# Scattering routed tokens batch by batch into expert regions, in a macaron block of two MoE FFNs around RWKV-6 attention

**Profile.** How to read it: one execution, slowest core, us unless ns; L and a number is a source line. 1 busy time by engine, 2 the same in 40 slices (tenths; PEclk the granted TensorE clock), 3 DMA queues, 4 the chain that set the end, 5 groups by cost and what they waited for, 6 DMA issues and landing times. The chain is left out here.

```text
span 1183.1 us, 23314 instructions
## 1 busy us (share of the span) xinstructions
PE 972.6 (82%) x7476; PEld 803.3 (68%) x7477; DVE 815.3 (69%) x1756; ACT 410.9 (35%) x748; POOL 611.9 (52%) x774
## 2 busy tenths in 40 slices
PE   4634799999993589999999999996532799999995
PEld 3634699999993256675757667675422699999994
DVE  6766476777763447989898897975249276767774
ACT  1130334344440144262544535242122244344441
POOL 5452466666663604546383744533218266666663
PEclk9999999999997689999999999997565699999998
DMA  7940112111110010020202101010134112121110
GB/s 244 372 135 0 51 50 64 51 60 57 55 39 23 18 37 5 15 74 1 72 0 71 42 29 54 1 55 16 39 134 158 36 51 65 53 63 51 52 50 11
DMA packets 45835, 72.53 MB, mean 61 GB/s; under 512 B 7437, under 2 KB 32461, under 8 KB 45776
## 3 DMA queue, kind: packets, MB, share of 16 engines
q1 hardware_dynamic: 28368, 38.19, 9.3%
q0 software_dynamic: 8960, 25.18, 6.9%
q10 hardware_dynamic: 8448, 8.39, 2.1%
HBM read 48.15 MB, written 25.95 MB: 63 GB/s over the span
## 5 line engine op out<-in xcount | busy, mean ns | idle before, releaser
L695 PE MATMUL ps_y<-wo_high,hidden_t_high 128*128 128x256 f32 x560 | 162.7, 290 | 5.2 <-DVE hidden_t_low L626 5.2
L695 PE MATMUL ps_y<-wo_high,hidden_t_low 128*128 128x256 f32 x560 | 157.0, 280 | 0.0
L695 PE MATMUL ps_y<-wo_low,hidden_t_high 128*128 128x256 f32 x560 | 156.9, 280 | 0.0
L1115 POOL TENSOR_TENSOR x_mixed<-x_mixed,xn_t 128x512 f32<-128x512 f32 x80 | 111.1, 1420 | 39.7 <-DVE x_mixed L1238 39.7
L695 PE MATMUL ps_h<-w_high,xn_t_high 128*128 x280 | 117.9, 421 | 0.5 <-issue 0.5
L695 PE MATMUL ps_h<-w_low,xn_t_high 128*128 x280 | 111.5, 398 | 0.0
L695 PE MATMUL ps_h<-w_high,xn_t_low 128*128 x280 | 111.3, 398 | 0.0
L695 PEld LDWEIGHTS ps_y<-wo_high,hidden_t_high 128*128 128x128 f32 x560 | 105.7, 189 | 6.2 <-issue 6.2
L1132 POOL TENSOR_TENSOR y_rstd<-y_var,minus_half 128x16 f32<-128x16 f32 x8 | 23.7, 2966 | 165.6 <-DVE y_var L1282 165.6
L762 ACT ACTIVATE xn_t_high<-ps_xt 128x256 fp32r<-128x256 f32 x70 | 27.0, 385 | 236.3 <-PE ps_xt L705 236.3
L777 ACT ACTIVATE hidden_t_high<-ps_ht 128x512 fp32r<-128x512 f32 x140 | 76.3, 595 | 90.9 <-PE ps_ht L727 90.9
(11 more groups left out here) (202 smaller groups left out, 2322.8 us busy)
## 6 DMA issues: line engine op xcount, KB each, us to landing
stage<-in_L_ffn_W SPq DMA_DIRECT2D x8, 1024.0 KB, 10.4
rows_after_attention<-row_out SPq DMA_DIRECT2D x8, 1024.0 KB, 4.3
x_in<-in_L_attn_x SPq DMA_DIRECT2D x8, 512.0 KB, 4.5
rows_of_x<-xn ACTq DMA_DIRECT2D x8, 512.0 KB, 7.0
rows_of_x<-x_in ACTq DMA_DIRECT2D x8, 512.0 KB, 10.5
b<-in_L_ffn_b SPq DMA_DIRECT2D x8, 512.0 KB, 11.2
x_in<-after_ffn SPq DMA_DIRECT2D x8, 512.0 KB, 3.8
row_out<-after_ffn SPq DMA_DIRECT2D x8, 512.0 KB, 3.9
```

The costliest lines, as they stand in the source:

```text
L695: m = mm.matmul(out_, lhs, rhs, start=first and n == 0, stop=last and n == 3 * len(pairs) - 1)
L1115: g.tensor_tensor(xs[i][:, c, :], xs[i][:, c, :], xt[:, c, 1:T + 1], ALU.add).then_inc(s["xs_made"], 1)
```

**Starting point.**

| | before |
|---|---|
| median of 3 (lowest to highest), us | 1197.99 (1196.45 to 1201.87) |
| profiled execution: time, span, us | 1184.91, 1183.1 |
| mean granted TensorE clock | 0.927 |
| busy PE, DVE, ACT, POOL, us | 972.6, 815.3, 410.9, 611.9 |
| first expert product of FFN 1, of FFN 2, at us | 126.77, 930.69 |
| routing choices of the last batch done at us | 69.71, 877.26 |

**Computes.**

```python
def ffn(x, W_router, W1, b1, Wo, bo, gamma, beta):      # x: (4096, 256)
    expert = argmax(x @ W_router, -1)                   # W_router: (256, 4)
    h = gelu(einsum('th,ehi->tei', x, W1) + b1)         # W1: (4, 256, 1024)
    y = einsum('te,tei->ti', one_hot(expert), h) @ Wo + bo + x
    return layer_norm(y) * gamma + beta

x = x + 0.5 * ffn(layernorm(x), ...)                    # x: (8, 512, 256) float32
x = x + rwkv6_attention(layernorm(x), ...)
x = x + 0.5 * ffn(layernorm(x), ...)
```

**Modification.** Each expert gets a fixed region of 4224 rows in a DRAM tensor `rows_by_expert`. While routing goes on, a running count per expert gives each token of a batch its slot, and four indirect DMAs (128 rows each) write the batch's rows there, with the token's number in 16 extra columns. At the end 128 spare rows per expert fill the last tile, and a short table gives the first row and the expert of each of the 35 tiles. A tile of `ffn` is then a contiguous block, loaded by SP with a plain DMA; the index of the output scatter is read from the row. The weights are split once, during the first routing; the high parts stay in SBUF, the low parts (5 MB) are stored to DRAM during the first FFN and loaded again late in attention, whose buffers lie over them. The batch loop of the first routing is unrolled, and ScalarE instead of VectorE normalises there.

```diff
+def running_places(v, dve, sh, seq, hot_made, sums_made, carried):
+    dve.wait_ge(hot_made, seq + 1)
+    flat = lambda t: t[:].rearrange("p e t -> p (e t)")
+    v.tensor_tensor_scan(flat(sh.sums), flat(sh.go_on), flat(sh.hot), 0.0, ALU.mult, ALU.add).then_inc(sums_made, 1)
+    dve.wait_ge(sums_made, seq + 1)
+    v.tensor_copy(sh.hot[:, :, 0:1], sh.sums[:, :, TB:TB + 1]).then_inc(carried, 1)
+
+def count_places(mm, sh, out):
+    by_expert = out.rearrange("p (e t) -> p e t", e=E)
+    mm.matmul(by_expert, sh.before[:], sh.hot[:, :, 1:TB + 1], start=True, stop=False)
+    return mm.matmul(by_expert, sh.ones[:], sh.sums[:, :, 0:TB], start=False, stop=True)
+
+def tables(v, dve, sh, own, totals, spare_at, first_row, expert, spare_made, tabled):
...
+    v.tensor_scalar(spare_at[:], totals, sh.lane_id[:, 0:1], None, ALU.add).then_inc(spare_made, 1)
+    step(v.tensor_tensor(more[:], totals.unsqueeze(2).to_broadcast([P, E, NT]), sh.edge[:], ALU.is_gt))
+    step(v.tensor_reduce(tiles[:].unsqueeze(2), more[:], AX.X, ALU.add))
...
+def put(g, last_row, bucket, at, rows_):
+    return g.indirect_dma_start(out=bucket, out_offset=bass.IndirectOffsetOnAxis(ap=at, axis=0), in_=rows_,
+                                in_offset=None, bounds_check=last_row, oob_is_err=False)
 def choose_experts(...):
...
+                for b in range(B):
+                    sp.dma_start(rows[:, batch(b), 0:C], src_v[b]).then_inc(x_in[b], 16)
+                start_ffn_loads(sp, sh, d)
...
+                def scatter(b):
+                    pool.wait_ge(s["beta"], b + 1)
+                    pool.wait_ge(s["slots"], b + 1)
+                    for t in range(TB * b, TB * b + TB):
+                        put(g, last_row, bucket, slot_at[:, t:t + 1], rows[:, t, :]).then_inc(rows_made, 16)
...
+                for b in range(B + 2):
+                    if b < B:
+                        scale(b)
+                    if b > 1:
+                        scatter(b - 2)
+                    if b in LOW_BY_POOL:
+                        low(LOW_BY_POOL[b])
+                pool.wait_ge(s["spare"], 1)
+                for e in range(E):
+                    put(g, last_row, bucket, spare_at[:, e:e + 1], sh.spare_rows[:]).then_inc(rows_made, 16)
+                pool.wait_ge(rows_made, ROWS_STORED)
...
+                def slots(b):
+                    dve.wait_ge(s["ps_places"], b + 1)
+                    places = pp[b % 2][:, 0:E * TB].rearrange("p (e t) -> p e t", e=E)
+                    v.tensor_tensor(sh.products[:], places, sh.hot[:, :, 1:TB + 1], ALU.mult
+                                    ).then_inc(s["multiplied"], 1)
+                    dve.wait_ge(s["multiplied"], b + 1)
+                    v.tensor_reduce(sh.slot_f[:].unsqueeze(2), sh.products[:].rearrange("p e t -> p t e"), AX.X, ALU.add
+                                    ).then_inc(s["routed"], 1)
+                    dve.wait_ge(s["routed"], ROUTED * b + 5)
+                    v.tensor_scalar(slot_at[:, batch(b)], sh.slot_f[:], 0.0, None, ALU.add).then_inc(s["slots"], 1)
...
+LOW_BY_DVE = {4: 0, 6: 2, 8: 4}
+LOW_BY_POOL = {5: 1, 7: 3}
-def place_tokens(sh, onehot, index, expert, loads=None):
...
 def ffn(...):
+            @block.sync
+            def _(sp):
+                def gather(j, r):
+                    at_least(sp, s["scatter_at"], j - 3)
+                    at = sp.value_load(first_row[0:1, ds(j)], min_val=0, max_val=SPARE)
+                    sp.dma_start(row[r], bucket[ds(at, P), :]).then_inc(got_row[r], 16)
+                sp.wait_ge(rows_made, stored_rows)
+                for j in range(3):
+                    gather(j, j)
+                if also:
+                    also(sp)            
...
 def attention(...):
                 def step(i, a, b, c):
+                    if c:
+                        at_least(sp, rows_made, scattered(i - 1))
+                        sp.dma_start(xr, row(src_v[ds(i - 1)])).then_inc(res_got, 16)
...
-                    if c:
-                        upto(sp, "row_made", i)
-                        sp.dma_start(row(dst_v[ds(i - 1)]), whole[:]).then_inc(stored, 16)
-                    if b:
-                        at_least(sp, stored, 16 * i)
-                        upto(sp, "zn_made", i)
-                        sp.dma_start(xr, row(src_v[ds(i)])).then_inc(res_got, 16)
...
+                def scatter(seq):
+                    upto(pool, "row_made", seq + 1)
+                    upto(pool, "slots", seq + 1)
+                    g.tensor_tensor(paused[:], sh.lane[:, 0:1], sh.lane[:, 0:1], ALU.add)
+                    for t in range(TB):
+                        put(g, last_row, bucket, slot_at[:, t:t + 1], whole[:, t, :]).then_inc(rows_made, 16)
+                def low_back():
+                    last = B - 1
+                    bk.filled(pool, "r1", last)
+                    for e in range(E):
+                        part = slice(e * CC * I, (e + 1) * CC * I)
+                        g.dma_start(sh.low[:, part], low_kept_at[:, part].bitcast(F32R)).then_inc(sh.low_back, 16)
+                    bk.filled(pool, "v1", last)
+                    bk.filled(pool, "g1", last)
+                    g.dma_start(sh.low[:, WO_AT:WO_AT + LOW_WO], low_kept_at[:, LOW_W1:LOW_W1 + LOW_WO].bitcast(F32R)
+                                ).then_inc(sh.low_back, 16)
-                def step(i, a, b, c):
+                def step(i, a, b, c, d):  
+                    if d:
+                        scatter(i - 2)
+                    if isinstance(i, int) and i == B - 1:
+                        low_back()
                     if c:
                         group_normalise(i - 1)
...
                     if b:
                         keep_near(i)
+                    if d:
+                        slots(i - 2)
```

More of the change, by code:

```diff
@@ L27 @@
 NS = NT + E - 1
+RW = 2 * C + 16
+CAP = NTOK + P
+SPARE = E * CAP
 NONE = 2 * NTOK
@@ L61, in load_constants @@
     sh.before = sh.sb("before", [P, P])
-    sh.count = sh.sb("count", [P, P])
-    sh.token = sh.sb("token", [P, NT])
-    sh.steps = sh.sb("steps", [P, NS + 1])
+    sh.lane_id = sh.sb("lane_id", [P, NS])
+    sh.steps = sh.sb("steps", [P, NS])
+    sh.tile_row = sh.sb("tile_row", [P, NS])
+    sh.edge = sh.sb("edge", [P, E, NT])
+    sh.origin = sh.sb("origin", [P, E])
+    sh.go_on = sh.sb("go_on", [P, E, TB + 1])
+    sh.spare_rows = sh.sb("spare_rows", [P, RW])
+    sh.hot = sh.sb("onehot", [P, E, TB + 1])
+    sh.sums = sh.sb("running", [P, E, TB + 1])
+    sh.products = sh.sb("slot_products", [P, E, TB])
+    sh.slot_f = sh.sb("slot_float", [P, TB])
     sh.w_router = sh.sb("w_router", [P, CC, E])
@@ new lines, in _, with place_ffn_weights @@
+            g.memset(sh.go_on[:, :, 0:1], 0.0)
+            g.memset(sh.spare_rows[:, 2 * C:RW], float(NONE)).then_inc(ready, 1)
+            pool.wait_ge(ready, 1)
+LOW_W1 = E * CC * I
+LOW_WO = IC * C
+WO_AT = LOW_W1 + 8
+ARENA = WO_AT + LOW_WO + E * I
+def place_ffn_weights(sh):
+    sh.w1_high = sh.sb("w1_high", [P, E, CC, I], F32R)
+    sh.wo_high = sh.sb("wo_high", [P, IC, C], F32R)
+    with ExitStack() as once:
+        low = sh.low = sh.sb("low", [P, WO_AT + LOW_WO], F32R, ctx=once)
+    sh.arena = sh.sb("arena", [P, ARENA])
+    w1, wo, b1 = sh.arena[:, 0:LOW_W1], sh.arena[:, WO_AT:WO_AT + LOW_WO], sh.arena[:, ARENA - E * I:ARENA]
+    sh.w1 = w1.rearrange("p (e c i) -> p e c i", e=E, c=CC)
+    sh.wo = wo.rearrange("p (k n) -> p k n", n=C)
+    sh.w1_low = low[:, 0:LOW_W1].rearrange("p (e c i) -> p e c i", e=E, c=CC)
+    sh.wo_low = low[:, WO_AT:WO_AT + LOW_WO].rearrange("p (k n) -> p k n", n=C)
+    sh.b1 = b1.rearrange("p (e i) -> p e i", e=E)
+    sh.bo = sh.sb("bo", [P, C])
+    sh.gamma = sh.sb("gamma", [P, C])
@@ new lines, in count_places, with step @@
+def count_places(mm, sh, out):
[3 more added lines that the diff above has]
+def tables(v, dve, sh, own, totals, spare_at, first_row, expert, spare_made, tabled):
+    a = lambda name, shape: sh.sb(name, shape, ctx=own)
+    more, tiles, ends = a("more", [P, E, NT]), a("tiles", [P, E]), a("ends", [P, E])
+    past, gap, jumps, jump = a("past", [P, E, NS]), a("gap", [P, E]), a("jumps", [P, E, NS]), a("jump", [P, NS])
+    n = [0]
+    def step(ins):
+        n[0] += 1
+        ins.then_inc(tabled, 1)
+        dve.wait_ge(tabled, n[0])
+    v.tensor_scalar(spare_at[:], totals, sh.lane_id[:, 0:1], None, ALU.add).then_inc(spare_made, 1)
+    step(v.tensor_tensor(more[:], totals.unsqueeze(2).to_broadcast([P, E, NT]), sh.edge[:], ALU.is_gt))
+    step(v.tensor_reduce(tiles[:].unsqueeze(2), more[:], AX.X, ALU.add))
+    step(v.tensor_tensor_scan(ends[:], sh.ones[:, 0:E], tiles[:], 0.0, ALU.mult, ALU.add))
+    step(v.tensor_scalar(gap[:], tiles[:], -float(P), float(CAP), ALU.mult, ALU.add))
+    step(v.tensor_tensor(past[:], sh.steps[:].unsqueeze(1).to_broadcast([P, E, NS]),
+                         ends[:].unsqueeze(2).to_broadcast([P, E, NS]), ALU.is_ge))
```

(203 more changed lines are left out.)

463 lines of the change are left out of this document (170 added, 293 removed).

**Predicted.** Where the change acts, a serial wait between routing and experts was taken to bound the kernel. 1198 - 66 (gaps) + 5 (first routing) + 12 (attention) = 1149 us, range 1127 to 1176.

**Outcome.** The edit cost 2.0% of the run time.

| | before | changed |
|---|---|---|
| median of 4 (lowest to highest), us | 1197.22 (1188.07 to 1201.87) | 1215.94 (1208.51 to 1217.01) |
| ratio, 95% interval | | 1.0204 (1.0149 to 1.0258) |
| profiled execution, span, us | 1184.91, 1183.1 | 1216.55, 1214.8 |
| mean granted TensorE clock | 0.927 | 0.904 |

What follows compares the result with a forecast made beforehand.

Steps and rivals of the forecast that it cites:

- The gain: Gaps from last one-hot to first expert product: removing the inverse permutation saves 35 us in FFN 1, 31 in FFN 2.
- The first routing: First routing: 32 scatters and two weight splits added, DMA already full, bytes about the same; 5 us charged.
- Attention: Attention: 32 scatters mostly hide in GpSimd's waits; small VectorE operations, late residual loads and GpSimd's pauses charged 12 us.
- The FFN tiles keep their pace: FFN tiles: bound by TensorE, they keep their pace, no change in time.
- The way to the other side: Attention chains slots, scatters, residual loads (64 us), GpSimd holds first routing 10 us: about 1206 us; chance of slower 0.04.

**Why the prediction was wrong.**

The main cause of the measured outcome: in attention a 0.32 us GpSimd add that the change puts ahead of a 2.34 us one delays a VectorE product, TensorE idles 1.94 to 2.08 us instead of 1.63 to 1.74, and its granted clock falls from 1.00 to 0.50 behind that in 5 of 6 rounds (59.5 to 66.3 us a round against 53.2 without a fall). By these rows the five falls cost some 45 us of the 49.8 us that attention grew. With that add alone moved to where GpSimd is idle, the kernel took 1178.4 us, 0.9881 of before, instead of 1215.94 us, 1.0204 of before; with both adds moved off VectorE's product it took 1169.29 us (0.9867), and attention was as long as before, 492.6 against 494.0 us. An add of the same size with nothing else, put into the kernel before, cost it 2.0%. The second cause is a ring of waits in the first routing; with it opened alone the kernel took 1182.45 us (0.9957), with both mended 1154.34 us (0.9639).

In the prediction's terms, two charges failed: 12 us for attention, which put TensorE's clock at nothing, and 5 us for the first routing, which left out the order of waits. Held against the stages of the two profiles, attention missed by 38 us, the first routing by 32 us and the gain by 13 us.

Point by point:

- **The gain (66 us from the two gaps between the last routing choice and the first expert product).** The mechanism was right and the size near: 53.3 us. (TensorE was not almost idle in those gaps, as the forecast has it, but busy 16.4 of 57.1 us and 16.7 of 53.4; the sum did not use that.) The second gap gave 29.3 of 31. The first gave 24.0 of 35, where the forecast counted four scatters of rows and four of spare rows: GpSimd came to it with eight scatters of rows in place of four and a 4.5 us weight split still to do, and the last scatter issued (127.4 us) lies 6.2 us ahead of the first tile load (133.58 us).
- **The first routing (5 us charged, since DMA was full and the bytes were the same).** This step failed; it measured 36.8 us. It weighed busy sums and left out the order of GpSimd's queue: the scale of the next batch stands behind scatters that wait, through three other engines, for the scale of the batch before. A batch took 12.6 to 17.1 us, with GpSimd idle 6.44 us of it; the DMA share in the window from 40 to 60 us even fell, from 1.05 to 0.65. With the scale moved ahead, the last routing choice came 21.4 us earlier. The 15.4 us that were left over are probably GpSimd's own work, 16.65 of 20 us from 60 to 80 us; that is argued, not tried.
- **Attention (12 us charged for small VectorE operations, late loads and GpSimd's pauses).** This step failed; it measured 49.8 us. The terms that it named cost less than charged: with the token-number add moved, rounds without a fall of the clock took 52.9 to 53.3 us where the kernel before took 52.5, some 5 us over eight rounds by estimate, and with both adds moved attention was no longer than before, with every slot, scatter and late load in place. The forecast saw that four scatters fit into GpSimd's idle time, and they did. It did not ask what a GpSimd operation of 0.32 us meets where it runs, and it left the TensorE clock out of the sum, though the clock of before is 1.00 from 460 to 800 us and so could only fall.
- **The FFN tiles keep their pace.** Right: 256.5 us in both, from the first expert product to attention's first statistics.
- **The way to the other side (1206 us, by slots, scatters and residual loads that chain up in each attention step).** Its time was close to the measured 1216 us by luck. Its first routing held by GpSimd (10 us) was right in kind, at 36.8 us. Its mechanism in attention was not: the first fall of the clock comes at 526 us, before attention's first scatter at 544.5 us, and without a fall rounds took 53 us with every scatter in place.

What stays open: why the clock falls behind some idles of a length and not behind others. Over the second to the seventh rounds of the profiles it fell behind none of 5 idles of 0.29 us, behind none of 6 of 1.63 to 1.74 us in the kernel before but 5 of 12 of 1.74 to 1.80 us where one or both causes were mended, behind 15 of 19 of 1.90 to 2.08 us. The idle makes a fall likelier; what else decides was not tried. The counts are of one execution of each kernel, and executions differ: that of before took 1184.91 us where the median beside the experiments was 1191.85, that with the useless add 1230.38 where the median was 1214.88.

**What to carry to other kernels.**

Before adding an operation to an engine with idle time, look at the place where it will stand: which instructions of other engines run beside it and get longer, as VectorE's product did beside GpSimd's add (2.98 us instead of 1.23), and whether TensorE waits for them; a third of a microsecond there cost 6 to 13 us in most rounds. When work is put on an in-order queue, follow the waits around: a queue whose next item feeds the engines that release its present one is a ring, and low busy time on all engines at once is its sign in the windows. TensorE's granted clock belongs in the sum of any change that moves a wait of TensorE, even by little.

**What the runs showed of the hardware.**

TensorE's clock fell from 1.00 to 0.50 behind idles as short as 1.74 us, in a stretch in which it was otherwise busy, and stayed there for 13 us and more while it worked on. The Trainium skill, "TensorE: Matmul & The Clock Gate", The HAM clock gate, says that a gate between two rates follows how busy TensorE has lately been; the two levels agree with these rows. The times of one kernel follow the clock: with the token add moved, ten executions took 1169.02 and 1170.46 us at a mean clock of about 0.942, 1177.39 to 1180.93 us at 0.934, and 1188.85 to 1193.66 us at 0.924. That each step is one fall more was not shown; only one of the ten has a profile.

In the first routing an indirect DMA of 128 rows takes GpSimd 0.97 us in most cases, with 0.30 us between two, and 2.31 and 3.02 us where VectorE's weight split runs beside it (at 55.82 and 103.39 us in the changed kernel).
